# Attention's steps written out in a new order, with one chain of reciprocal roots a step

**Profile.** How to read it: one execution, slowest core, us unless ns; L and a number is a source line. 1 busy time by engine, 2 the same in 40 slices (tenths; PEclk the granted TensorE clock), 3 DMA queues, 4 the chain that set the end, 5 groups by cost and what they waited for, 6 DMA issues and landing times.

```text
span 664.6 us, 12419 instructions
## 1 busy us (share of the span) xinstructions
PE 595.9 (90%) x4086; PEld 552.6 (83%) x4086; DVE 459.2 (69%) x1059; ACT 270.8 (41%) x481; POOL 395.2 (59%) x462
## 2 busy tenths in 40 slices
PE   4877788888847978999999999999999999999994
PEld 2666788888845556998998998998998998999994
DVE  2775777777776814777877767987668877677653
ACT  4356565665541403543443423443415243433210
POOL 5278877877858447066565557666566754562223
PEclk9899999999976677999999999999999999999997
DMA  7469122122220127247347347557348455332213
GB/s 256 148 205 331 49 95 83 59 95 73 71 95 18 3 72 239 86 78 208 74 65 209 63 74 217 112 87 215 72 70 227 81 145 141 73 60 47 24 22 37
DMA packets 54298, 72.66 MB, mean 109 GB/s; under 512 B 9048, under 2 KB 45788, under 8 KB 53984
## 3 DMA queue, kind: packets, MB, share of 16 engines
q0 software_dynamic: 17488, 31.16, 24.4%
q1 hardware_dynamic: 35920, 39.16, 17.9%
q10 hardware_dynamic: 832, 1.58, 0.7%
HBM read 47.84 MB, written 24.04 MB: 108 GB/s over the span
## 4 chain that ended last, share of the span: by engine, by line
PE 64%; DVE 11%; POOL 9%; issue 9%; ACT 3%; DMA 2%; DVEq 1%; ACTq 0%; POOLq 0%; SPq 0%
PE psum L326 19%; PE psum L328 18%; PE psum L327 18%; PE psum L947 3%; PE psum L962 3%; PE psum L846 2%; POOL rs_xy L376 2%; DVE glo L1325 2%; DMA wraw<-attn_wT 1%; ACT z L692 1%; DVE W1lo L1308 1%; DVE st_y L351 1%; DVE ghi L1323 1%; DVE ysb L1154 1%; ACT yn L733 1%
## 5 line engine op out<-in xcount | busy, mean ns | idle before, releaser
L633 POOL DMA_INDIRECT out<-yb,scur x77 | 123.8, 1608 | 146.2 <-DVE yb L1297 134.5
L775 ACT ACTIVATE g<-psum,b1c 128x512 f32<-128x512 f32 (+2 forms) x168 | 101.7, 613 | 131.2 <-PE psum L328 127.3
L326 PE MATMUL psum<-W2hi,ghi 128*128 128x256 f32 (+1 forms) x536 | 151.9, 283 | 0.9 <-DVE yu L1293 0.9
L328 PE MATMUL psum<-W2hi,glo 128*128 128x256 f32 (+1 forms) x536 | 151.5, 283 | 0.0
L327 PE MATMUL psum<-W2lo,ghi 128*128 128x256 f32 (+1 forms) x536 | 151.2, 282 | 0.0
L326 PE MATMUL psum<-hThi,W1hi 128*128 128x512 f32 (+3 forms) x336 | 119.8, 356 | 2.9 <-issue 2.9
L328 PE MATMUL psum<-hThi,W1lo 128*128 128x512 f32 (+3 forms) x336 | 117.4, 349 | 0.0
L327 PE MATMUL psum<-hTlo,W1hi 128*128 128x512 f32 (+3 forms) x336 | 117.1, 348 | 0.0
L615 POOL DMA_INDIRECT xg<-token_rows,gcur x80 | 91.5, 1144 | 40.0 <-POOL gcur L608 21.8
L1325 DVE TENSOR_TENSOR glo<-g,ghi 128x512 fp32r<-128x512 f32 (+2 forms) x168 | 100.6, 599 | 5.8
L326 PEld LDWEIGHTS psum<-W2hi,ghi 128*128 128x128 f32 (+1 forms) x536 | 101.1, 189 | 1.8 <-DVE yu L1293 1.6
(11 more groups left out here) (176 smaller groups left out, 1066.9 us busy)
## 6 DMA issues: line engine op xcount, KB each, us to landing
W1raw<-w SPq DMA_DIRECT2D x8, 1024.0 KB, 4.9
W2raw<-w SPq DMA_DIRECT2D x8, 1024.0 KB, 9.7
X<-x SPq DMA_DIRECT2D x16, 256.0 KB, 3.3
token_rows<-GB SPq DMA_DIRECT2D x16, 256.0 KB, 2.8
out<-x SPq DMA_DIRECT2D x16, 256.0 KB, 2.2
token_rows<-h SPq DMA_DIRECT2D x16, 256.0 KB, 2.6
out<-zeros SPq DMA_DIRECT2D x1, 1280.0 KB, 7.5
xg<-token_rows,gcur POOLq DMA_INDIRECT x80, 3.8
```

What stands on the lines that cost most here:

```text
L326: eng.matmul(dst, lh, rh, start=(i == 0), stop=False)
L328: mm = eng.matmul(dst, ll, rh, start=False, stop=(i == n - 1))
L633: pool.indirect_dma_start(out=out, out_offset=bass.IndirectOffsetOnAxis(ap=scur[:, t:t + 1].bitcast(U32), axis=0), in_=yb[:, t, :], in_off ...
L775: act.activation(g32[m % NG][:, 0:n], psum[:, m % 4, 0:n], ACT.Gelu_apprx_tanh, bias=b1c[:, e, m:m + 1]).then_inc(s_gelu, 1)
```

**Old kernel.**

| what | value |
|---|---|
| median of three runs | 666.66 us (665.96 to 666.67) |
| profiled execution: time, span | 666.3 us, 664.6 us |
| TensorE busy over the span | 595.9 us (90%) |
| VectorE, ScalarE, GpSimd busy | 459.2, 270.8, 395.2 us |
| first projection product starts | 16.59 us |
| y's root in the first two steps (start) | 24.61, 36.41 us |
| last yn of the chain (start) | 185.14 us |
| first expert product of the chain (start) | 252.95 us |

**Computes.**

```python
mod = (silu(c) @ wmod).reshape(B, 6, 1, 256)   # sa, ca, ga, sb, cb, gb; |ga| and |gb| at least 0.25
h = layernorm(x) * (1 + ca) + sa
q, v = h @ Wq.T, h @ Wv.T
state = scan(lam * state + v)                  # along the sequence, lam = sigmoid(beta)
y = layernorm(q * state) * ln_gamma + ln_beta
x = x + ga * ((y * silu(h @ Wg.T)) @ Wo.T)
h = layernorm(x) * (1 + cb) + sb
x = x + gb * experts(h)                        # top 2 of 8, capacity 1,229, gelu, 256 -> 1024 -> 256
```

**Change tried.** The loops of the five engines are gone: all 16 steps are written out, each in a new order. One chain of roots a step covers x of group s+2, y of group s and h of group s-2, in tiles of three kinds. VectorE forms y before zg, and x's statistics run three groups ahead. The low part of Wo's scaled copy is made one step after the scaling, in steps 1, 2, 3 and 6. h2 follows three steps behind, and the last two groups' h2 are made on VectorE with two fused operations a tile. The rows of modulation that attention does not need at once are made in step 1. SyncE's loads of x, the zeros and the first expert's weights are spread between the stores. Eight filler products stand at the end of attention on TensorE. The last selection covers eight tiles instead of six.

```diff
-    TA = TILES - 3 * TG
+    TA = TILES - 4 * TG
...
-        mvs = {n: two(f"mv_{n}", [P, len(n), TG, 2]) for n in ("xy", "h")}
+        mv, ve, nm, rs, nr = (two(f"{n}_", [P, 3, TG] + last) for n, last in (
+            ("mv", [2]), ("ve", []), ("nm", []), ("rs", []), ("nr", [])))
...
-            with eng.Fori(2, GROUPS // 2 - 1) as i:
-                step(2 * i, 0)
-                step(2 * i + 1, 1)
...
+        XS, HS = 2, 2
+        WO_STEP = [0, 1, 2, 5]
+        LAST_H2 = GROUPS - 2
+        LAST_LG = GROUPS - 4
...
             # SyncE
+            for g in range(GROUPS):
+                store_rows(g)
+                if has(g + 2):
+                    store_x1(g + 2)
...
             # GpSimd
+            def rstds(s):
+                r = s % 2
+                kinds = [n for n, g in (("x", s + XS), ("y", s), ("h", s - HS)) if has(g)]
...
+                pool.tensor_scalar(ve[r][:, ks], mv[r][:, ks, :, 1], EPS, None, ALU.add).then_inc(s_rs, 1)
+                pool.tensor_scalar(nm[r][:, ks], mv[r][:, ks, :, 0], -1.0, None, ALU.mult).then_inc(s_rs, 1)
+                pool.wait_ge(s_rs, rstd_done(s, 2))
+                pool.tensor_tensor(rs[r][:, ks], ve[r][:, ks], neghalf[:, ks], ALU.pow)\
+                    .then_inc(s_rs, 1 if scaled.stop > scaled.start else 2)
...
+            for s in range(-2, GROUPS):
+                if has(s - 3):
+                    h2_normed(s - 3)
+                    h2_scaled(s - 3)
+                    h2_shifted(s - 3)
+                if s - 1 in WO_STEP:
+                    scaled_wo_lo(WO_STEP.index(s - 1))
+                rstds(s)
+                if s in WO_STEP:
+                    scaled_wo(WO_STEP.index(s))
...
             # ScalarE
+            x_normed(0)
+            act.wait_ge(s_attnw, 16)
+            for w in (1, 0, 2):
+                act.activation(whi[:, w], wraw[:, w], ACT.Copy).then_inc(s_whi, 1)
+            h_rows(0)
+            h_hi(0)
+            for s in range(GROUPS):
+                if has(s - 4):
+                    h2_turned(s - 4)
+                if has(s - 1):
+                    y_normed(s - 1)
+                if has(s + 1):
+                    x_normed(s + 1)
+                if has(s - 1):
+                    y_affine(s - 1)
...
+                if has(s + 1):
+                    h_rows(s + 1)
+                if has(s - 1):
+                    z_hi(s - 1)
+                if has(s + 1):
+                    h_hi(s + 1)
+                gate_of(s)
...
             # TensorE
+            for s in range(GROUPS):
...
+                values(s)
...
+                queries(s)
+                if has(s - 1):
+                    turn_yn(s - 1)
+                if has(s + 1):
+                    turn_xn(s + 1)
+                if has(s - 4):
+                    logits(s - 4)
+                turn_y(s)
...
+                gates_of(s)
+                if has(s - 3):
+                    turn_h2(s - 3)
...
+                if has(s - 1):
+                    outputs_of(s - 1)
+
+            turn_yn(GROUPS - 1)
+            logits(GROUPS - 4)
+            pe.wait_ge(s_gate, GROUPS)
+            spin_attention(6)
+            outputs_of(GROUPS - 1)
...
             # VectorE
+            for s in range(GROUPS):
+                states(s)
+                y_product(s)
...
+                if has(s - 1):
+                    gated(s - 1)
+                if has(s - 4):
+                    logits_in(s - 4)
+                y_stats(s)
+                if has(s - 1):
+                    z_lo(s - 1)
+                means("y", s)
+                if has(s + 1):
+                    h_lo(s + 1)
...
+                if has(s - 1):
+                    residual(s - 1)
+                if has(s + 3):
+                    x_stats(s + 3)
+                if has(s - 1):
+                    h_stats(s - 1)
...
+            select(slice(0, TA), 0)
+            gated(GROUPS - 1)
+            logits_in(GROUPS - 4)
+            z_lo(GROUPS - 1)
+            last_rows(GROUPS - 2)
+            residual(GROUPS - 1)
+            h_stats(GROUPS - 1)
+            means("h", GROUPS - 1)
+            logits_in(GROUPS - 3)
+            last_rows(GROUPS - 1)
+            select(slice(0, TA), 1)
```

More of the change, by code:

```diff
@@ L173, in adaln_block @@
         st = {n: two(f"st_{n}", [P, TG, 6]) for n in "xyh"}
-        mvs = {n: two(f"mv_{n}", [P, len(n), TG, 2]) for n in ("xy", "h")}
[L176 to L183, removed]
+        mv, ve, nm, rs, nr = (two(f"{n}_", [P, 3, TG] + last) for n, last in (
+            ("mv", [2]), ("ve", []), ("nm", []), ("rs", []), ("nr", [])))
+        KIND = {"x": 0, "y": 1, "h": 2}
         xn = two("xn", [P, TG, D])
@@ L266, in adaln_block @@
         s_mv = {n: sem(f"meanvar_{n}") for n in "xyh"}
-        s_rs = {n: sem(f"rstd_{n}") for n in ("xy", "h")}
+        s_rs = sem("rstd")
+        s_h2a, s_h2v = sem("last_h2_part"), sem("last_h2")
         (s_xn, s_xT, s_h32, s_hhi, s_hlo, s_v, s_q, s_g, s_state, s_y, s_gate, s_yT, s_yn, s_ynT, s_z, s_zg, s_zghi,
@@ L362, in scaled_x @@
[L362 to L400, removed]
+        def has(g):
+            return 0 <= g < GROUPS
@@ L402, in adaln_block, with rstd_done, h2_done @@
+        def rstd_done(s, part=4):
+            return 4 * (s + 2) + part
+        XS, HS = 2, 2
+        WO_STEP = [0, 1, 2, 5]
+        LAST_H2 = GROUPS - 2
+        LAST_LG = GROUPS - 4
+        def h2_done(eng, g):
+            eng.wait_ge(s_h2 if g < LAST_H2 else s_h2v, TG * (g + 1 if g < LAST_H2 else g + 1 - LAST_H2))
         BX, BV, BQ, BG, BY, BN, BO, BH = range(8)
@@ L405, in bank, with logits_at @@
             return psum[:, b, :].rearrange("p (k n) -> p k n", k=2)
+        def logits_at(g):
+            late = g - LAST_LG
+            return psum[:, BH if late < 0 else (BX, BV, BQ, BN)[late], 0:TG * E]
         block = keep.enter_context(nc.Block())
@@ L429, in _ @@
             sp.dma_start(MB[:, :, 0, :], mod_rows[:, 0, :].partition_broadcast(P)).then_inc(s_ga, 16)
+            for g in range(XFIRST, XFIRST + 2):
+                load_x(g, g % 2)
             sp.wait_ge(s_modrow, 4)
@@ L458, in _, with store_x1, store_rows @@
[L458 to L462, removed]
+            def store_x1(g):
+                sp.wait_ge(s_x1, g + 1)
+                need(sp, s_x1c[g % 2], 16 * (g // 2))
+                sp.dma_start(out_t[:, TG * g:TG * g + TG, :], x1[g % 2][:]).then_inc(s_x1c[g % 2], 16)
+            def store_rows(g):
+                sp.dma_start(rows_t[:, TG * g:TG * g + TG, D:2 * D],
+                             GB[:, g // GPB, :].unsqueeze(1).broadcast_to([P, TG, D])).then_inc(s_gbout, 16)
+                h2_done(sp, g)
+                need(sp, s_h2out[g % 2], 16 * (g // 2))
+                hold(sp)
+                sp.dma_start(rows_t[:, TG * g:TG * g + TG, 0:D], h2[g % 2][:]).then_inc(s_h2out[g % 2], 16)
@@ new lines, in _ @@
+            store_x1(0)
+            for g in range(XFIRST + 2, GROUPS):
+                load_x(g, g % 2)
+            store_x1(1)
+            sp.wait_ge(s_mb, 32)
+            for g in range(GROUPS):
+                store_rows(g)
+                if has(g + 2):
+                    store_x1(g + 2)
+                if g == 2:
+                    sp.wait_ge(s_zeros, 1)
+                    sp.dma_start(out_t[:, TILES:, :], zeros[:].unsqueeze(1).broadcast_to([P, ET, D])).then_inc(s_zero, 16)
+                if g == 4:
+                    sp.dma_start(W1raw[:], w1[0].rearrange("(k p) f -> p k f", p=P)).then_inc(s_w1, 16)
+                if g == 6:
+                    sp.dma_start(W2raw[:], w2[0].rearrange("(k p) d -> p k d", p=P)).then_inc(s_w2, 16)
+                if g == 8:
+                    sp.dma_start(b2r[:], b2.partition_broadcast(P)).then_inc(s_b2, 16)
@@ L551, in split_first @@
                         .then_inc(s_w2lo, WP // 2)
[L553 to L563, removed]
+            def rstds(s):
+                r = s % 2
+                kinds = [n for n, g in (("x", s + XS), ("y", s), ("h", s - HS)) if has(g)]
+                a, b = KIND[kinds[0]], KIND[kinds[-1]] + 1
+                ks, scaled = slice(a, b), slice(a, min(b, KIND["h"]))
+                if has(s + XS):
+                    pool.wait_ge(s_mv["x"], TG * (s + XS + 1))
@@ L564, in step @@
                     need(pool, s_xn, TG * (s + 1))
-                    pool.wait_ge(s_mv["x"], TG * (s + 3))
                 if has(s):
+                    pool.wait_ge(s_mv["y"], TG * (s + 1))
                     need(pool, s_yn, TG * (s - 1))
[L568 to L572, removed]
+                if has(s - HS):
+                    pool.wait_ge(s_mv["h"], TG * (s - HS + 1))
@@ new lines, in h2_normed, with h2_scaled @@
+            def h2_normed(g):
+                q = g % 2
+                pool.wait_ge(s_rs, rstd_done(g + HS))
+                for t in range(TG):
+                    pool.tensor_scalar(xn2[q][:, t, :], x1[q][:, t, :], nm[q][:, KIND["h"], t:t + 1],
```

(247 more changed lines are left out.)

338 lines of the change are left out of this document (69 added, 269 removed).

**After the run.** New time over old: 0.9694, so faster.

The changed kernel takes 647.2 us (median of four runs, 644.23 to 648.3) against 666.66 us: a ratio of 0.9694, with a 95% interval of 0.9679 to 0.9709, so some 3.1% faster. The profiled execution takes 647.61 us, its span is 645.8 us instead of 664.6.

What follows compares the result with a forecast made beforehand. The prediction took a ring of waits through the engines to set attention's step, with no engine full. Early steps -12, later steps -7, start -2 and tail +1 made -20 us: 647 us, between 638 and 657 us.

Steps and rivals of the forecast that it cites:

- this ring: Attention: no engine is full, a ring of waits sets the step, 10.1 us from one reciprocal root to the next.
- The later steps: Eleven later attention steps: each falls from 10.05 to 9.4 us, -7 us in all.
- what is left of the ring: From y's transpose over statistics, root and yn: 7.0 us against some 6.4 us of TensorE's work, so TensorE still waits.
- TensorE's own time: TensorE's work in an attention step: 8.8 us, becoming about 9.4 us with the wait that remains.
- The early steps: Four early attention steps: each falls from 12.4 to 9.4 us, -12 us in all.
- The one root a step: GpSimd in attention: one root a step instead of two, with no saving of its own stated.
- The start: Start: xn goes ahead of the weights' rounding and two small products leave the first step, -2 us.
- The tail: End of attention: fused h2 rows, more rows to select and filler products on TensorE, +1 us.
- take it over whole: Routing and expert stages behind attention: they start when the last logits come, so they keep the whole -20 us.
- feared late transfers: Stores, loads and x1 in one queue: a late transfer stops VectorE; 670 us at 10.9 us a step; slower 0.06.
- shared wait of h and y: Attention: h and y wait in one root; 670 us if every step took 10.9 us; slower 0.06.

**Why the total came out as forecast, and where the steps did not.**

**The main cause.** Before the change, TensorE waited each step for a ring through all engines: y's statistics, root, yn, its transposes, z, zg, and behind it the next y. (GpSimd's own chain of two roots and h2 ended within 0.2 us of it, so it was about as long.) The change takes y out of the ring and puts y's statistics right behind zg on VectorE, and the step falls from 10.05 us to 8.5, which is TensorE's own work (busy for 29.95 of 30 us). With zg put back ahead of y, and nothing else, the kernel took 668.6 us against 668.2 of the kernel before: all of the gain was gone, though GpSimd had one root a step and time to spare. With x's statistics and z's low part put back ahead of y's statistics, and y left ahead of zg, it took 661.2 us, with a step of 9.7 us, of which 0.5 is a zg slowed by GpSimd's sums. The prediction named this ring and the move of y ahead of zg as what breaks it, and was right in that. It did not name the place of y's statistics, and three moves in the kernel before (y ahead of zg, yn's transposes behind the projection q, xn ahead of z), without that place and with two roots a step, brought nothing (669.1 us against 668.2, ratio 1.000); whether the place of y's statistics or GpSimd's chain held that kernel back is not shown.

**The later steps: the term was half of what it measured.** The step of the prediction was that what is left of the ring takes 7.0 us against 6.4 us of TensorE's work between y's transposes and those of yn, so that TensorE still waits and a step takes 9.4 us. That step failed. One step of the changed kernel:

```profile
106.12 0.66 PE L882 MATMUL psum<-ident,ysb 128*128 128x128 f32 x4
...
111.08 1.02 ACT L688 ACTIVATE yn<-psum,nr,rs 128x256 f32<-128x256 f32 x2 [1.77 <-POOL nr L532]
...
112.71 0.60 PE L882 MATMUL psum<-ident,yn 128*128 128x128 f32 x4
```

From the end of y's transposes (106.8 us) to the end of yn (112.1) 5.3 us pass, not 7.0. TensorE comes to yn's transposes 5.9 us after those of y (112.7), and yn is ready. Eleven steps gave 14.6 us, not 7. TensorE's own time was also put too high: the busy time of a stretch with waits gave 8.8 us a step, without waits it is 8.5. One of the eleven, with the last scaling of Wo, still takes 10.2 us, as GpSimd goes through the scaled copy, h2 and the low part without a gap.

**The early steps.** Forecast -12 us, measured -10.2. The reason given was Wo's low part in a step of its own and h2 a step later. With the low part put back into the step of the scaling, and the fourth scaling into the early steps, these steps took 6.7 us more: 2.9 in the step that got the fourth scaling, 3.7 in the three ahead of it. So the moves of Wo hold for the larger part; what the later h2 gave was not taken alone. The steps did not become 9.4 us each: they are 8.2, 12.2, 10.5 and 8.3 us. In the second, VectorE makes the rows of modulation that were put off from the start (34.82 to 38.18 us), y comes late, TensorE waits 1.7 us for it, and GpSimd, which has waited 4.8 us for ScalarE's rounding of Wo, still waits 2.4 us more for VectorE's means. In the third, GpSimd goes through the scaled copy, h2 and the low part without a gap.

**The one root a step** was listed among the causes with no price. With h's root in a chain of its own the kernel took 652.1 us, and a step 9.05 us: 0.5 us a step.

**The start.** Forecast -2 us, for xn ahead of the weights' rounding; measured +1.6. xn did come earlier (7.3 instead of 11.5 us), but h also needs the columns of modulation, whose weights are now issued behind a second small load and used from 10.5 us on instead of 8.0. In the six traces with the new start the first projection begins between 16.1 and 18.4 us and y's first root between 24.2 and 26.9; in the two with the old one at 16.6 and 16.9, and at 24.6 and 25.4. So the 2 us were not there, and the +1.6 lies within what traces differ by.

**The tail.** Forecast +1 us, measured +0.4.

**The routing and expert stages "take it over whole".** That failed in the profiled executions by 4.7 us. TensorE idles in the first expert because ScalarE holds its gelus behind the rounding of the second expert's W2, which has not landed. With that load put ahead of W1's the kernel took 640.8 us (ratio 0.9595), and the stretch fell from 46.9 to 41.5 us. It is no consequence of the change, as three kernels with a slow attention showed a wait of 3.6 to 5.3 us.

So the total, -20 us forecast and -18.8 between the two profiled executions (-19.5 between the medians), is a sum whose errors cancel, and that it came so close is luck: the later steps gave 7.6 us more than forecast, the start 3.6, the early steps 1.8 and the first expert 4.7 us less, and tail and routing together 1.2 us more. The feared late transfers and the shared wait of h and y did not show: between 100 and 160 us neither VectorE nor TensorE waits for a transfer, and TensorE no longer waits for yn.

**What to carry to other kernels.**

Where no engine is full and each step is as long as the last, write down the ring from one step's result to the next step's same result, and count everything that stands ahead of each link in its engine's queue, also work that the link does not need. Moving one link out of the ring pays only if the remaining ring gets shorter than the fullest engine's own work; a single move can be necessary and yet bring nothing alone. And look at what stands in line behind a wait for a load: a load that nothing urgent needs can hold urgent work back, if it is waited for in the same queue.

**What the runs showed of the hardware that was not expected.**

The same VectorE subtraction of two tiles of 128x512 took 0.67 us in the changed kernel and 1.14 us with h's root in its own chain, in each of eight later steps, and the product zg 0.71 and 1.05 us; in the slower case they began while GpSimd worked on two tiles. In the changed kernel it is the other way about: GpSimd's second addition of a step begins inside zg and takes 1.19 us instead of 0.72. So what begins second is held up, and a shift of less than a microsecond decides whether VectorE, which is on the ring, or GpSimd, which has time to spare, pays. The Trainium skill ("SBUF — State Buffer", section "SBUF: two separate sides") says that a VectorE operation with two inputs from SBUF and a GpSimd operation that reads SBUF lock a pair of ports against each other, and the one that starts later is blocked for the whole instruction of the other. The traces agree: the subtraction that began at 113.52 us ended at 114.66, 0.6 us after GpSimd's addition at 114.10, and the addition that began at 114.61 ended at 115.80, 0.6 us after zg at 115.20. That the step grew by half a microsecond for this reason alone is not shown, as no run took GpSimd's additions away.

Short waits can also cost clock: with zg ahead of y, TensorE idled 1.3 us at a time, once a step, and behind some of these waits its granted clock stood at 0.50 (1.2 GHz) for some 3 us, where the changed kernel, busy for 29.95 of 30 us, kept 1.00 from start to end of the later steps. They do not always: the kernel before idled as much in all (busy for 26.22 of 30 us), in waits of at most some 1.0 us, and kept 1.00 there.
